# Forming the product with the norm's weights on POOL instead of DVE in a conditioned, quantized feed-forward kernel

## What was changed

The product `gw = g * norm_w` goes from DVE to POOL. There it stands after the conditioned input of the tile four ahead and before the variance of the step's own tile. On DVE the token sums, the bias and maximum of a tile three ahead, and the residual stand between the gate and the maximum; the gate now also waits until the `gw` of two tiles before is done, since it writes the `g` that POOL reads.

```diff
@@ POOL, step(s), after zT of the tile four ahead
                 t = s
                 if t.live:
+                    if t.first_is(0):
+                        pool.wait_ge(normw_loaded, 16)
+                    done(pool, g_ready, t)
+                    done(pool, gq_ready, t.ahead(-2))
+                    pool.tensor_tensor(gw[:, t.j, :], g[:, t.j, :], normw_rows[:], ALU.mult).then_inc(gw_ready, 1)
+                t = s
+                if t.live:
                     col = slice(t.j, t.j + 1)
                     done(pool, ss_ready, t)
                     pool.tensor_tensor(var[:, col], ss[:, col], eps_col[:], ALU.add).then_inc(var_ready, 1)
@@ DVE, gate(t)
                 done(dve, x3_ready, t)
                 done(dve, rr_ready, t)
+                done(dve, gw_ready, t.ahead(-2))
                 dve.scalar_tensor_tensor(out=g[:, t.j, :].rearrange("p (b n) -> p b n", b=2), in0=ps_x3[:, :, 0:HB],
                                          scalar=inv1[:, t.j:t.j + 1], in1=rr[:, t.j, :].rearrange("p (b n) -> p b n", b=2),
                                          op0=ALU.mult, op1=ALU.mult).then_inc(g_ready, 1)
-
-            def weigh(t, h_tile):
-
-                if t.first_is(0):
-                    dve.wait_ge(normw_loaded, 16)
-                done(dve, g_ready, t)
-                if h_tile.live:
-                    hidden_waits(h_tile)
-                dve.tensor_tensor(gw[:, t.j, :], g[:, t.j, :], normw_rows[:], ALU.mult).then_inc(gw_ready, 1)
@@ DVE, live_step(s)
                 t = s.ahead(COND_AHEAD)
                 gate(s)
+                if t.live:
+                    hidden_waits(t)
                 if s.first_is(0):
                     sum_tokens(s.ahead(SUM_AHEAD - 1))
                 elif s.ahead(SUM_AHEAD).live:
                     sum_tokens(s.ahead(SUM_AHEAD))
-                weigh(s, t)
                 if t.live:
                     bias_max(t)
                 if s.ahead(-DOWN_BEHIND).live and not s.first_is(TILES - 1):
                     residual(s.ahead(-DOWN_BEHIND))
                 gate_max(s)
```

## The computation

```python
def _L0_cond_ref(v, q, W3, b3, W2, b2):
    q_emb = jax.nn.relu(q @ W3 + b3)
    n = v.shape[1]
    v_sum = jnp.sum(v, axis=1, keepdims=True)
    x = (n * v + v_sum) * q_emb[:, None, :]
    return jax.nn.relu(x @ W2 + b2)

def _quant_input(x):
    s = 127.0 / jnp.clip(jnp.max(jnp.abs(x), axis=-1, keepdims=True), 1e-05, None)
    return jnp.clip(jnp.round(x * s), -128.0, 127.0) / s

def _L0_ffn_ref(x, w13, w2, norm_w):          # x (128, 32, 256), hidden width 704
    xq = _quant_input(x)
    x13 = jnp.einsum('bsd,fd->bsf', xq, w13)
    x1, x3 = jnp.split(x13, 2, axis=-1)
    gated = jnp.square(jax.nn.relu(x1)) * x3
    inner = gated * rsqrt(mean(gated * gated) + 1e-5) * norm_w
    iq = _quant_input(inner)
    return jnp.einsum('bsh,dh->bsd', iq, w2)

out = x + _L0_ffn_ref(_L0_cond_ref(x, cond_1024, W3, b3, W2, b2), w13, w2, norm_w)
```

## The kernel as it stood

| | |
|---|---|
| median time | 196.42 us |
| the profiled execution's own span | 194.3 us |
| PE (TensorE matmul) busy | 180.0 us, 93% |
| DVE busy | 164.2 us, 85% |
| ACT (ScalarE) busy | 145.7 us, 75% |
| POOL busy | 107.9 us, 56% |
| PE busy from 80 to 120 us | 40.00 of 40.00 us |
| DVE, POOL busy from 80 to 120 us | 37.38, 23.76 of 40.00 us |
| `gw` on DVE, 128x704, 32 times | 889 ns each |

### Its profile

How to read it: one execution, slowest core, us unless ns; L and a number is a source line. 1 busy time by engine, 2 the same in 40 slices (tenths; PEclk the granted TensorE clock), 3 DMA queues, 4 the chain that set the end, 5 groups by cost and what they waited for, 6 DMA issues and landing times.

```text
span 194.3 us, 4682 instructions
## 1 busy us (share of the span) xinstructions
PE 180.0 (93%) x1262; PEld 167.3 (86%) x1262; DVE 164.2 (85%) x389; ACT 145.7 (75%) x302; POOL 107.9 (56%) x303
## 2 busy tenths in 40 slices
PE   7348977999999999999999999999999999999983
PEld 4127965899999999999999999999999999999972
DVE  1076689999999999999999999999999999888881
ACT  3155576788888888888888888888888888888851
POOL 2287398666565655566666656565655666222220
PEclk9965897899999999999999999999999999999999
DMA  6953001112232221212222222222131232112203
GB/s 132 310 194 153 27 27 32 56 54 83 70 96 81 66 86 59 79 35 84 77 81 81 81 81 81 81 81 78 57 82 43 79 120 54 54 57 89 74 3 108
DMA packets 14840, 15.87 MB, mean 82 GB/s; under 512 B 1648, under 2 KB 14192, under 8 KB 14832
## 3 DMA queue, kind: packets, MB, share of 16 engines
q1 hardware_dynamic: 14832, 15.77, 26.9%
HBM read 11.57 MB, written 4.19 MB: 81 GB/s over the span
## 4 chain that ended last, share of the span: by engine, by line
PE 77%; DVE 7%; ACT 5%; DMA 4%; issue 3%; POOL 2%; SPq 1%; DVEq 0%; POOLq 0%
PE ps_x L429 36%; PE ps_out L460 19%; PE ps_h L411 15%; PE ps_turn_g L440 5%; DMA xT<-x_turned 4%; DVE g L581 3%; PE ps_turn_h L421 2%; ACT r L539 1%; ACT rr L542 1%; ACT iqT L528 1%; DVE gw L592 1%; DVE gmax L596 1%; ACT gg L562 1%; POOL rms L374 1%; DVE hq L617 0%
## 5 line engine op out<-in xcount | busy, mean ns | idle before, releaser
L429 PE MATMUL ps_x<-w_hi,xqT 128*128 128x352 f32 x256 | 84.2, 330 | 1.7 <-DVE g L581 1.1
L429 PE MATMUL ps_x<-w_lo,xqT 128*128 128x352 f32 x256 | 83.1, 328 | 0.0
L429 PEld LDWEIGHTS ps_x<-w_hi,xqT 128*128 128x128 f32 x256 | 49.3, 193 | 2.5 <-issue 2.2
L429 PEld LDWEIGHTS ps_x<-w_lo,xqT 128*128 128x128 f32 x256 | 49.2, 192 | 0.1
L460 PE MATMUL ps_out<-w_hi,iqT 128*128 128x256 f32 x180 | 46.8, 295 | 0.8 <-ACT iqT L528 0.8
L411 PE MATMUL ps_h<-w2c_sb,zT 128*128 128x256 f32 x128 | 36.1, 408 | 5.7 <-POOL zT L356 5.7
L539 ACT ACTIVATE r<-ps_x,inv 128x704 f32<-128x704 f32 x32 | 27.2, 849 | 15.4 <-PE ps_x L429 15.2
L581 DVE SCALAR_TENSOR_TENSOR g<-ps_x,inv,rr 128x704 f32<-128x704 f32 x32 | 30.4, 950 | 9.6 <-ACT rr L542 8.2
L460 PE MATMUL ps_out<-w_lo,iqT 128*128 128x256 f32 x150 | 37.1, 283 | 0.0
L362 POOL TENSOR_TENSOR var<-ss,eps_col 128x1 f32<-128x1 f32 x32 | 6.3, 196 | 54.8 <-ACT gg L562 54.8
L460 PEld LDWEIGHTS ps_out<-w_hi,iqT 128*128 128x128 f32 x180 | 34.0, 189 | 1.0 <-ACT iqT L528 1.0
(11 more groups left out here) (60 smaller groups left out, 245.4 us busy)
## 6 DMA issues: line engine op xcount, KB each, us to landing
xT<-x_turned SPq DMA_DIRECT2D x32, 128.0 KB, 2.1
x_res<-x SPq DMA_DIRECT2D x32, 128.0 KB, 2.2
out<-y SPq DMA_DIRECT2D x32, 128.0 KB, 1.9
w_raw<-w SPq DMA_DIRECT2D x2, 704.0 KB, 7.7
w_raw<-w SPq DMA_DIRECT2D x1, 768.0 KB, 4.5
normw_rows<-norm_w SPq DMA_DIRECT2D x1, 352.0 KB, 5.7
w2c_sb<-w_cond SPq DMA_DIRECT2D x1, 256.0 KB, 4.2
embed_sb<-embed SPq DMA_DIRECT2D x1, 193.0 KB, 2.5
```

What stands on the lines that cost most here:

```text
L429: last = pe.matmul(ps[:, bank, 0:HB], xqT[:, t.j, k, :], w[:, part, k, cols], start=(n == 0), stop=(n == len(parts) - 1))
```

## Expected

The prediction took a DVE-POOL loop of 5.45 us a tile, over TensorE's 5.24, as the bound: 5.9 us over 28 tiles, 1.7 near the end and 0.7 last, about 8 us in all; 204.3 us, between 199.5 and 208.

## On the chip

The edit cost 6.6% of the run time.

The changed kernel took 208.82 us (median of four runs, 208.56 to 209.24) against 196.44 us for the kernel before on the same chip: a ratio of 1.0663, interval 1.0628 to 1.0697. It is 6.6% slower, 12.4 us; the forecast was 204.3 us with a range up to 208.

A forecast was written before the change was run, and what follows sets the result against it.

The forecast's parts named there:

- Taking 0.89 us off DVE wins nothing: Middle tiles: TensorE sets the pace at 5.24 us without a gap, so taking the 0.89 us product off DVE gains nothing.
- The product costs 1.68 us on POOL: The moved product on POOL takes 1.68 us, as the one POOL subtraction of the same shape shows.
- The loop is 5.41 us, taken as 5.45: Gate 0.95, handing over 0.03, product 1.68, variance to floor 1.38, handing back 0.10, step to next gate 1.27 us.
- 0.21 more for each of 28 tiles, 5.9 us: The loop, taken as 5.45 us, exceeds TensorE's tile by 0.21 us on each of 28 tiles, 5.9 us.
- no slack of TensorE would absorb the loss: DVE paces the gates from first to last, so the added time shows in full.
- POOL by itself says the same: POOL waited 1.43 us before the variance and gets 1.68 more, so a tile takes 5.24 + 0.25 = 5.49 us.
- The tail, 1.7 us on three tiles and 0.7 behind the last gate: Near the end, a loop of about 5.25 against 4.69 us costs 0.56 on three tiles; last floor 0.7 later.
- The other side, 198 us if the product took 1.5 us and the loop hid under TensorE's tile: Product undisturbed on POOL takes 1.5 us, loop closes at 5.23 us, only the tail is lost: about 198 us.

## Review

### Why the prediction was right about the direction and too low in time

**The main cause.** Moving the product to POOL made a serial loop through two engines longer than TensorE's 5.24 us per tile: gate on DVE, product on POOL, variance to floor on POOL (the floor is the least value that the row's maximum may have), step and rounding on DVE, next gate. It measured 5.56 us. Of the 12.8 us between the two profiled executions, 6.4 us were lost in twenty tiles in the middle, 4.7 us in the six tiles before them, where POOL was late with the product as well, and 1.7 us behind them. With the step reading the floor of the tile before, and every POOL instruction kept, a tile fell to 5.23 us, TensorE was full again, and the kernel took 198.0 us in place of 208.8. With the product back on DVE in its old place and the change's other waits kept, the time was that of the kernel before (ratio 0.9996).

**Taking 0.89 us off DVE wins nothing: right.** DVE's busy time fell from 164.2 to 144.7 us, and DVE spent the gain waiting for POOL, 27.0 us over the span for the product alone. With the step freed from the wait for its own floor, too, a tile took 5.23 us and not less.

**The product costs 1.68 us on POOL: right.** It measured 1711 ns. The Trainium skill, "GPSIMD Engine Reference", section "Key points", puts DVE at about twice POOL's speed for elementwise work; 1711 to 889 ns here is a factor of 1.92, so the trace agrees.

**The loop is 5.41 us, taken as 5.45: the kind was right, the size too small.** In the changed trace the terms are gate 0.95, handing over 0.07, product 1.67, variance to floor 1.37, handing back 0.10, and from step to next gate 1.33 and 1.44 in turn, 1.39 in the mean: 5.55. The mis-sized term is the last, which the prediction put at 1.27 from one tile of the kernel before. With POOL's two passes over the conditioned input cut to a quarter of their width, it is 1.12 and 1.06, and the tile 5.27 us. So about 0.3 us of it is DVE's rounding held up beside POOL's passes: the small rounding (256 columns) takes 0.28 or 0.70 us and the large one (704 columns) 0.58 or 0.89, by what POOL does at that moment. In the middle of the kernel before they took at most 0.47 and 0.75: there POOL's pass had begun 0.31 to 0.36 us ahead of the rounding that it met, and now, as the step waits for POOL's floor and both engines go on at the same moment, 0.06 to 0.11 us. The Trainium skill, "SBUF — State Buffer", section "SBUF: two separate sides", calls the port pair that DVE and POOL share "an exclusive lock, not a bandwidth split": of a POOL instruction and a DVE one in a two-port mode or with two SBUF inputs, the one that starts first keeps it for its whole instruction. The trace agrees in part: POOL's pass kept its 0.61 us, and DVE's small rounding, which started 0.06 us after that pass, ended 0.15 us behind it. In the run with one POOL pass left out, a large rounding recorded 0.03 us ahead of the other pass was still the one held up, to 1.03 us; so at such distances the recorded starts do not tell which comes first. Whether the rounding runs in a two-port mode no run shows.

**"0.21 more for each of 28 tiles, 5.9 us": this is the step that failed.** It took the loss of the middle for that of every tile up to the last three. Twenty tiles in the middle lost 0.32 each, 6.4 us where 4.2 were forecast. The first six lost 4.7 us where 6 x 0.21 = 1.3 were forecast, the larger miss. The loop was set against 5.24 us from the first tile on, but from the fourth to the seventh gate the kernel before needed only 5.01 us a tile. And up to the fourth gate POOL was late with the product, a delay for which the sum had no term, as the changed kernel's timeline from 22 to 40 us shows:

```profile
23.42 0.20 POOL L353 TENSOR_TENSOR total_q<-total,qemb 128x8 f32<-128x8 f32 x1 [2.34 <-DVE total L621]
...
24.34 1.69 POOL L364 TENSOR_TENSOR gw<-g,normw_rows 128x704 f32<-128x704 f32 x1
...
26.07 0.89 DVE L595 TENSOR_REDUCE gmax<-gw 128x1 f32<-128x704 f32 x1 [2.39 <-POOL gw L364]
...
27.32 1.90 POOL L324 TENSOR_TENSOR w_lo<-w_raw,w_hi 128x768 fp32r<-128x768 f32 x1
...
32.69 0.89 DVE L595 TENSOR_REDUCE gmax<-gw 128x1 f32<-128x704 f32 x1 [1.57 <-POOL gw L364]
```

The first product stood behind POOL's conditioning of a later tile, which had waited 2.34 us for token sums that DVE forms behind the gate; so it started 1.5 us after its gate. A weight split (1.90 us) came next and the conditioning of one more tile, and only then the second product. The maximum waited 2.39 and 1.57 us. With the first four products on DVE the way from the first to the fourth gate was 17.38 us, as before (17.23; changed 20.51), though the timed gain of that run, 1.3%, was smaller than the 1.6% of this difference. With one of POOL's two conditioning passes left out it was 19.51 us, 1.0 less; the split was not varied by itself, so its share stays open.

That no slack of TensorE would absorb the loss was right: all 32 gates together waited 0.9 us for it. The forecast's terms add up to 8.3 us, which it rounded to about 8; the two traces lie 12.8 us apart.

**"POOL by itself says the same", 5.49 us a tile: wrong.** This second working took POOL for full. Adding the product to POOL's work and taking off its wait treated the gaps between its instructions as work. With its whole list kept, POOL went at 5.23 us a tile once the step no longer waited for the floor; and with one pass of 0.62 us left out it waited for the gate and the tile still took 5.45 us. In the middle POOL's place in the loop counted, and its load only by holding up DVE's rounding.

**The tail, 1.7 us on three tiles and 0.7 behind the last gate: the first too much, the second right.** The last five tiles together lost 1.1 us, and what follows the last gate 0.7. The last four took 5.11 to 5.19 us each in the changed kernel, but only the last two of before ran at 4.7. This excess hid a part of the miss at the start.

**The other side, 198 us if the product took 1.5 us and the loop hid under TensorE's tile,** did not come about: the product took 1.71 us. The loop was near that edge all the same: with POOL's two passes cut to a quarter, and the product still on POOL, it measured 5.27 us against 5.24.

### What to carry to other kernels

Before work is moved to an idler engine, walk the loop that it joins, from one gate to the next through every engine and semaphore, and compare its length with the tile of the engine that paces the kernel; busy shares (POOL at 56%) say nothing on this. Where another engine waits for a short result that stands behind a long instruction, ask whether it may use a value that is a tile old: here that brought a tile from 5.56 to 5.23 us, with another row's floor in the result. To put the long instruction behind the short ones was not tried, and here it would not help by an estimate from the timeline: the sum of squares is there at 105.18, and 1.37 us to the floor, 1.67 of product and 0.89 of maximum, which needs the product, bring the step to 109.1, where it started at 107.48. Price the first tiles by their own trace, since there the pace and the helpers' load are not those of the middle.

### What the runs showed of the hardware

DVE and POOL hold each other up in both directions. With the product back on DVE, but just ahead of the maximum, a one-column POOL instruction that started within 0.05 us after the product, which has two operands in SBUF, took 0.89 to 0.92 us in place of 0.19. That kernel was 4.1% slower than the one before, with no work moved between engines, and with the product in its old place the loss was gone (ratio 0.9996); that the collision makes up all of it is argued from the trace. In the other direction, DVE's rounding of 704 columns took 0.58 or 0.59 us in the middle of the runs when it started 0.09 us or more ahead of POOL's pass over 256 columns, which itself then took up to 0.96 us in place of 0.61, and 0.75 to 1.03 us when that pass had begun before it or began 0.03 us after it. DVE's gate, which reads one operand from PSUM, stayed at 0.94 or 0.95 us in all runs.
